# Linear attention: four output rows ahead of a chunk's first token product, four behind its last

### Which function is being tuned?

```python
x = x + _L0_attn_ref(_layernorm(x), Wq, Wk, Wv, Wo, bo)

def _L0_attn_ref(x, Wq, Wk, Wv, Wo, bo):   # h = dh = 64
    q = relu((x @ Wq).reshape(b, s, h, dh)) * SCALE
    k = relu((x @ Wk).reshape(b, s, h, dh))
    v = (x @ Wv).reshape(b, s, h, dh)
    kv = einsum('bsid,bsjd->bsdj', k, v)
    out = einsum('bsid,bsdj->bsij', q, kv)
    q_norm = einsum('bsid,bsd->bsi', q, k.sum(axis=2))
    out = out / (q_norm[..., None] + EPS)
    return out.reshape(b, s, h * h) @ Wo + bo
```

### Which lines change?

Where a chunk before exists, `step` of TensorE now computes output rows 0 to 3 of that chunk between the projections and the first token product, and each later piece of eight rows starts four rows further on; behind the last token product (g = 15) rows 60 to 63 are left. The two waits move along: for the output banks to have been added (`y_added`), and for the chunk before to be written out (`out_kept`), which `attend(c, 0)` also asks for.

```diff
         def step(c, k):
             projections(c, k)
+            if inside(c - 1, NLC):
+                if inside(c - 2, NLC):
+                    pe.wait_ge(y_added, c - 1)
+                pe.wait_ge(out_kept, c * NT)
+                outputs(1 - k, 0, 4)
             for g in range(NT):
                 attend(c, g)
                 if g % 2 == 1 and inside(c - 1, NLC):
-                    if g == 1 and inside(c - 2, NLC):
-                        pe.wait_ge(y_added, c - 1)
-                    outputs(1 - k, 4 * (g - 1), 4 * (g + 1))
+                    outputs(1 - k, 4 * g, min(4 * g + 8, LH))
```

### Where does the old version spend its time?

How to read it: one execution, slowest core, us unless ns; L and a number is a source line. 1 busy time by engine, 2 the same in 40 slices (tenths; PEclk the granted TensorE clock), 3 DMA queues, 4 the chain that set the end, 5 groups by cost and what they waited for, 6 DMA issues and landing times. The chain is left out here.

```text
span 2745.4 us, 80415 instructions
## 1 busy us (share of the span) xinstructions
PE 2448.5 (89%) x32396; PEld 1896.3 (69%) x32396; DVE 1613.4 (59%) x4013; ACT 1116.2 (41%) x2893; POOL 723.8 (26%) x1567
## 2 busy tenths in 40 slices
PE   6999999989998999999999999795677777778988
PEld 4888888863446999999999999242445555554644
DVE  2777777757885444444444443283676676665954
ACT  2787877861001222222222222303444344434565
POOL 1777777730000000000000000003444444403620
PEclk7999999999999999999999999797898898877999
DMA  2111111125000000000000001004333333200000
GB/s 78 34 32 31 32 32 31 32 73 156 1 1 11 9 9 9 9 14 9 9 13 11 9 9 37 10 1 117 95 97 93 95 95 95 73 1 8 3 9 31
DMA packets 74026, 104.04 MB, mean 38 GB/s; under 512 B 5384, under 2 KB 62992, under 8 KB 72720
## 3 DMA queue, kind: packets, MB, share of 16 engines
q1 hardware_dynamic: 73744, 99.80, 12.6%
HBM read 91.00 MB, written 8.65 MB: 36 GB/s over the span
## 5 line engine op out<-in xcount | busy, mean ns | idle before, releaser
L982 ACT COPY a_v_sb<-banks 128x512 f32<-128x512 f32 x256 | 168.9, 660 | 546.7 <-PE banks L909 546.7
L998 DVE SCALAR_TENSOR_TENSOR a_q_sb<-banks,a_ks_sb 128x512 f32<-128x512 f32 x256 | 177.0, 691 | 267.0 <-PE banks L909 267.0
L909 PE MATMUL banks<-a_xnc_sb,xT_sb 128*64 128x128 f32 x4096 | 269.6, 274 | 7.4 <-DMA a_xnc_sb<-a_xn 6.8
L909 PE MATMUL banks<-a_xnc_sb,a_wv_sb 128*64 128x128 f32 x4096 | 268.6, 273 | 0.0
L1088 POOL COPY e_share_sb<-e_weight_sb 128x32 f32<-128x32 f32 (+1 forms) x8 | 1.6, 209 | 989.0 <-SPq L1043 921.8
L952 PE MATMUL banks<-a_out_sb,a_wo_sb 64*128 64x128 f32 x4096 | 261.2, 278 | 0.9 <-DVE a_xc_sb L1019 0.9
L952 PEld LDWEIGHTS banks<-a_out_sb,a_wo_sb 64*128 64x128 f32 x4096 | 238.1, 188 | 9.2 <-DVE a_out_sb L1008 1.0
L909 PEld LDWEIGHTS banks<-a_xnc_sb,xT_sb 128*64 128x64 f32 x4096 | 233.2, 137 | 10.0 <-issue 8.3
L909 PEld LDWEIGHTS banks<-a_xnc_sb,a_wv_sb 128*64 128x64 f32 x4096 | 233.9, 137 | 0.0
L786 PE MATMUL banks<-a_xn_sb,a_wk_sb 128*64 128x512 f32 x1024 | 221.7, 596 | 2.4 <-PEq L97 2.4
L803 DVE SCALAR_TENSOR_TENSOR a_acc_sb<-banks,a_acc_sb 128x512 f32<-128x512 f32 x248 | 171.4, 691 | 41.6 <-PE banks L786 41.6
(11 more groups left out here) (292 smaller groups left out, 4977.1 us busy)
## 6 DMA issues: line engine op xcount, KB each, us to landing
s_keysT_sb<-ctxT SPq DMA_DIRECT2D x32, 516.0 KB
s_row_rstd_sb<-s_key_rows SPq DMA_DIRECT2D x32, 516.0 KB, 9.9
x_raw_sb<-ctx SPq DMA_DIRECT2D x128, 128.0 KB, 2.1
s_raw_sb<-ctx SPq DMA_DIRECT2D x32, 510.0 KB
a_wo_sb<-a_wo SPq DMA_DIRECT2D x2, 2048.0 KB, 31.7
xT_sb<-xT SPq DMA_DIRECT2D x1, 2048.0 KB, 7.9
a_wk_sb<-a_wk SPq DMA_DIRECT2D x1, 2048.0 KB, 9.3
a_x<-xT_sb SPq DMA_DIRECT2D x1, 2048.0 KB, 13.9
```

Source lines behind the costliest of these rows:

```text
L909: last = pe.matmul(bank[r * LD:(r + 1) * LD, i * LN:(i + 1) * LN], w[:, h * LD:(h + 1) * LD], xnc[k][:, r, :], start=True, stop=True)
L982: act.copy(v[:, :, g * HB:(g + 1) * HB], v_bank[g % 2][:, :].rearrange("p (h n) -> p n h", n=LN)).then_inc(v_kept, 1)
L998: dve.scalar_tensor_tensor(q[:, :, g * HB:(g + 1) * HB], q_bank[g % 2][:, :].rearrange("p (h n) -> p n h", n=LN), 0.0, sums, ALU.max, ALU. ...
```

### What were the times without the change?

| | before |
|---|---|
| median of three runs | 2745.64 us |
| the profiled execution's own time | 2747.22 us |
| its span in the trace | 2745.4 us |
| TensorE matmuls busy (PE) | 2448.5 us, 89% |
| weight loads busy (PEld) | 1896.3 us, 69% |
| VectorE busy (DVE) | 1613.4 us, 59% |
| ScalarE busy (ACT) | 1116.2 us, 41% |
| GpSimd busy (POOL) | 723.8 us, 26% |

### What was predicted before the run?

The prediction took TensorE to bound the token stage; 0.90 us in each of chunks 1 to 14 (12.6 us) plus 0.19 us in the last gave 12.8 us less, 2732.8 us, 8 times in 10 between 2730 and 2738 us.

### Faster or slower?

About level: a run takes 0.31% less time than it did.

| | before | after |
|---|---|---|
| median | 2748.17 us (13 runs, 2741.95 to 2753.30) | 2738.95 us (13 runs, 2734.84 to 2748.13) |
| the profiled execution's own time | 2747.22 us | 2738.95 us |
| its span in the trace | 2745.4 us | 2736.9 us |
| from one chunk's first projection to the next's | 53.59 us | 52.92 us |

The ratio is 0.9969, with a 95% interval of 0.9957 to 0.9982: the kernel is faster by 0.31%. The ratios here are estimated from all the runs of both kernels and are not the quotient of the medians, which is 0.9966 here. The first column has ten more runs of the kernel before than the three that stand at the top of this document, whose median was 2745.64 us. For the experiments the kernel before ran twenty more times; one of these runs took 4928.82 us and is left out of the ratios and of the median of the other nineteen, 2748.40 us.

A forecast was written before the change was run, and what follows sets the result against it.

The forecast's parts named there:

- That the stage is bound by TensorE and rests in one place of a chunk: Token stage, sixteen chunks of some 54 us: TensorE hardly rests, except 1.01 us between last projection and first token product.
- That four rows cost 0.93 to 0.99 us: Between last projection and first token product: four rows fill the 1.01 us gap; one more shape switch delays perhaps 0.05 us.
- That the next projections come 0.93 to 0.99 us sooner: Behind a chunk's last token product: with four rows fewer there, the next projections start at about 1275.15 instead of 1276.11.
- That no new wait appears at the chunk's end: At the next chunk's projections: VectorE empties the query and value banks in time, so TensorE meets no new wait.
- The last chunk's 0.19 us: Last chunk of the token stage: gains only the 0.19 us VectorE waited, as its own outputs need the last group kept.
- The sum of 12.8 us: Whole token stage: 12.6 us from chunks 1 to 14 plus 0.19 us from the last chunk.
- 0.90 us for each of fourteen chunks: Token stage, chunks 1 to 14: each gains 0.90 us, 12.6 us together.
- The clock as the way to a slower kernel: Token stage: denser work holds the granted clock at 0.98, costing 17 us, ending at 2750 us; slower by over 0.2%: chance 0.02.
- The time, 2732.8 us: Whole kernel: forecast time after the 12.8 us gain; chance 0.88 for faster by over 0.2%.

### Why the gain was right in kind and too large in size

The main cause of the measured outcome is that TensorE's standstill between a chunk's last projection and its first token product, 1.01 us in each of fifteen chunks in which it waits for ScalarE's last copy of the values, is filled with output rows that had to be done anyway. With the rows behind the last token product halved but none put into the standstill, the kernel took 2748.6 us against 2748.40 us (ratio 0.9997, 0.9987 to 1.0008), and a chunk 53.59 us as before; with both it is 52.92 us. Fourteen chunks at 0.67 us and 0.06 us in the last make 9.4 us, or a ratio of 0.9966, which lies in the interval of the measured 0.9969 (0.9957 to 0.9982).

- **That the stage is bound by TensorE and rests in one place of a chunk: right.** From 1200 to 1400 us the matmuls were busy for 197.6 of 200 us before and for 200.0 us after.
- **That four rows cost 0.93 to 0.99 us and so fit the gap of 1.01 us nearly exactly, with one more switch of shape delaying the first token product by perhaps 0.05 us: wrong, and this is the step that failed.** Four rows occupy the gap for 1.26 us: 0.17 us in which no weights load as TensorE leaves the projections' shape, 0.89 us for sixteen instructions, and a fixed 0.20 us of the piece. The first token product starts 0.25 us later than it did. Before the change no idle time stood there beside the wait for the copy; now the 0.17 us is on the path. Without the two semaphore waits ahead of the rows the 0.17 us stayed. With a piece of the projections' own shape in the gap there was no idle time ahead of it, and 0.17 us came at the next change of shape, where the wait for ScalarE's copy would by itself have accounted for some 0.14 us. That the fixed 0.20 us of the piece is also the price of changing shape is argued: no run gave such a piece other weights without another shape. The Trainium skill, in TensorEngine Tiling (Array Packing), Key Properties, says that a change of the tiling mode drains TensorE. The 0.17 us without a load agrees with that; how it is spent within the array no run here shows.
- **That the next projections come 0.93 to 0.99 us sooner: slightly too much.** They come 0.89 us sooner. The 1.99 us of eight rows holds the fixed 0.20 us of the piece once, and a piece of four still pays it; halving 1.99 us shared it out. This is the same fault as in front, at the other end.
- **That no new wait appears at the chunk's end: right.** The projections stood without idle time. It is close, though: with all eight rows taken from there TensorE stood still for 0.92 us until VectorE had written group 13, and a chunk was back at 53.59 us. VectorE turned to the first query bank 1.34 us behind the first projection's start instead of 1.26 us, which held nothing up.
- **The last chunk's 0.19 us, the time that VectorE waited there: too much.** From its last token products to the last load of the output rows it saved 0.28 us (18.40 to 18.12 us). But its first token product also came 0.25 us later, of which 0.03 us came back, so the whole chunk gained 0.06 us. The prediction charged this chunk nothing in front.
- **The sum of 12.8 us: 3.4 us too much**, since 0.90 us for each of fourteen chunks was 0.67 us (0.89 us saved behind, 0.25 us lost in front, and 0.03 us back in the first piece of token products), and 0.19 us for the last was 0.06 us.
- **The clock as the way to a slower kernel: it did not come.** From 1200 to 1400 us the granted clock was 1.00 before and after. That rival rested on the 0.98 between 800 and 1000 us, which was a mean over more than this stage: from 850 to 860 us, ahead of the projections, the granted clock was 0.66, with the matmuls busy for 4.99 of 10 us, and in the rest of that window, token stage included, it was 1.00. In these windows of the kernel before, the granted clock is the third number from the end:

```profile
850.00:860.00 10.00, 4.99 (x58) 5.03 (x60) 0.94 (x2) 0.66 (x1) 2.12 (x3) 0.66 0.14 41
860.00:880.00 20.00, 20.00 (x372) 20.00 (x369) 8.04 (x12) 7.42 (x12) 0.00 (x0) 1.00 0.01 2
...
920.00:1000.00 80.00, 78.41 (x1992) 75.45 (x1988) 33.62 (x77) 21.69 (x49) 0.00 (x0) 1.00 0.03 8
```

- **The time, 2732.8 us, below the 2738.95 us measured:** 3.4 of the 6.2 us between them is the size of the gain, and 2.5 us is the starting point, as three runs of the kernel before had a median of 2745.64 us and thirteen had one of 2748.17 us. From that, 9.4 us less is 2738.7 us. The range went by the spread of three runs and was too narrow at the top.

The fourth row brought nothing: with three rows ahead and five behind a chunk also took 52.92 us, the first token product coming 1.04 us behind the projections. With eight ahead and none behind it took 53.59 us, as before the change; the numbers between four and eight were not run.

### What carries over to other kernels?

A standstill can be filled with work that must be done anyway, but the price of that work is its time as a separate piece, with what is lost ahead of it and behind it, and not its share of a longer piece. Measure two lengths of the piece to part the fixed cost from the cost per row; here 1.98 us for eight and 1.09 us for four give 0.20 us fixed, and 0.17 us of idle time stood ahead of the piece besides. Once the gap is full, each further row costs in front what it saves behind, and past some point the engine waits at the other end.

### What did the runs show of the hardware?

- Leaving the projections' tile shape (128\*64) for 64\*128 tiles cost 0.17 us without a weight load in each of fifteen chunks, with and without semaphore waits there. For 64\*64 tiles the same 0.17 us stood there, but a wait that ended about then would explain most of it. Within one shape the next piece's loads followed at once, over other banks and other weights, with a wait ahead that was already met: a projection group came each 0.87 us.
- Between token products (64\*64) and output rows (64\*128) the fixed part of a piece was 0.20 us for the rows and 0.15 us for the products. With seven pairs of pieces more in each chunk and the same work, a chunk took 55.42 us instead of 52.92 us, and the kernel was 0.91% slower (0.70 to 1.12%) than before the change, 2771.41 us against 2748.40 us.
- The kernel's time moved by some us from one execution to the next outside of the changed stage. In a later stage the same code got different clocks: in the window views below, the first is the kernel after, the second the kernel with three rows ahead and five behind; the granted clock, third from the end, was 0.88 and 0.90 in one and 0.85 and 0.86 in the other. Behind its last output rows the second took 1032.6 us to the end of its span, the first 1025.5 us. The clock of these two windows need not be the whole of that: the kernel before had 0.88 and 0.87 there and took 1025.3 us.

```profile
1991.00:2191.00 200.00, 147.01 (x1548) 102.41 (x1549) 135.06 (x343) 79.98 (x190) 87.74 (x114) 0.88 0.35 93
2191.00:2391.00 200.00, 152.49 (x1624) 106.42 (x1623) 141.76 (x361) 83.45 (x198) 88.00 (x114) 0.90 0.33 90
```

```profile
1991.00:2191.00 200.00, 149.75 (x1530) 105.58 (x1530) 133.98 (x340) 79.52 (x188) 87.68 (x114) 0.85 0.31 87
2191.00:2391.00 200.00, 153.43 (x1544) 108.47 (x1545) 134.26 (x342) 79.34 (x188) 87.11 (x113) 0.86 0.35 96
```
